# MLP quantisation without the two clipping passes, one statistics pass ahead of Mamba, and the step preparation on another function: a decoder of two blocks

**Trace summary.** How to read it: one execution, slowest core, us unless ns; L and a number is a source line. 1 busy time by engine, 2 the same in 40 slices (tenths; PEclk the granted TensorE clock), 3 DMA queues, 4 the chain that set the end, 5 groups by cost and what they waited for, 6 DMA issues and landing times.

```text
span 2859.1 us, 38541 instructions
## 1 busy us (share of the span) xinstructions
PE 2422.2 (85%) x14522; PEld 1327.3 (46%) x14522; DVE 1844.1 (64%) x2493; ACT 1765.5 (62%) x3461; POOL 1051.8 (37%) x813
## 2 busy tenths in 40 slices
PE   4888898889887798988988779898898877989889
PEld 2553545552454354554245435355425543545542
DVE  4575969653457696965345769696534576969643
ACT  2444969568344495956834459595673445959557
POOL 0001838533100192942410019294250002929415
PEclk9999998999899999999989989999998998989999
DMA  6000101003100010100400001010040000101003
GB/s 190 8 1 15 38 23 38 15 8 107 31 8 1 15 45 15 45 8 8 122 17 8 1 16 45 15 45 8 8 122 9 1 1 16 45 16 45 8 23 108
DMA packets 45860, 93.02 MB, mean 33 GB/s; under 512 B 9687, under 2 KB 27486, under 8 KB 45662
## 3 DMA queue, kind: packets, MB, share of 16 engines
q1 hardware_dynamic: 43486, 88.30, 9.9%
q10 hardware_dynamic: 2176, 2.10, 0.2%
HBM read 86.97 MB, written 3.41 MB: 32 GB/s over the span
## 4 chain that ended last, share of the span: by engine, by line
PE 54%; DVE 19%; issue 10%; ACT 10%; POOL 6%; DMA 1%; SPq 0%; DVEq 0%; POOLq 0%; ACTq 0%
PE ps L1474 16%; PE ps L1468 8%; POOL region L496 5%; ACT region L583 4%; PE ps L1290 4%; PE ps L1307 4%; PE ps L1203 4%; DVE region L870 3%; PE ps L1322 3%; PE ps L1190 3%; DVE region L1028 2%; PE ps L1195 2%; PE ps L1231 2%; DVE stats L818 2%; PE ps L1419 1%
## 5 line engine op out<-in xcount | busy, mean ns | idle before, releaser
L453 POOL TENSOR_TENSOR rstd<-var_eps,minus_half 128x2 f32<-128x2 f32 x72 | 53.1, 738 | 1099.9 <-DVE var_eps L829 973.5
L481 POOL TENSOR_TENSOR region<-region 128x512 f32<-128x512 f32 x256 | 327.2, 1287 | 239.6 <-DVE region L1077 233.1
L681 ACT ACTIVATE region<-region,small 128x510 f32<-128x510 f32 x512 | 368.5, 720 | 43.9 <-DVE region L1077 16.5
L1468 PEld LDWEIGHTS ps<-ident,region 128*128 128x128 f32 x1920 | 246.8, 145 | 290.7 <-issue 224.1
L583 ACT ACTIVATE region<-ps,region 128x256 f32<-128x256 f32 (+1 forms) x512 | 222.0, 446 | 198.9 <-DVE region L870 198.9
L689 ACT ACTIVATE region<-region 128x512 f32<-128x512 f32 x480 | 337.1, 707 | 0.3
L1077 DVE TENSOR_TENSOR_SCAN region<-region,ps 128x512 f32<-128x512 f32 x256 | 312.5, 1221 | 24.4 <-ACT region L681 6.3
L1468 PE MATMUL ps<-ident,region 128*128 128x128 f32 x1920 | 296.0, 279 | 37.8 <-ACT region L689 37.8
L723 ACT ACTIVATE region<-ps,small 128x1024 f32<-128x1024 f32 x256 | 271.3, 1111 | 58.9 <-PE ps L1506 58.9
L1307 PE MATMUL ps<-ident,region 128*128 128x128 f32 x1408 | 213.5, 298 | 110.4 <-ACT region L583 60.8
L1474 PE MATMUL ps<-region,ident 128*128 128x512 f32 x512 | 268.7, 610 | 0.0
(11 more groups left out here) (218 smaller groups left out, 4397.3 us busy)
## 6 DMA issues: line engine op xcount, KB each, us to landing
region<-c_dram SPq DMA_DIRECT2D x64, 512.0 KB, 3.7
region<-gates_dram SPq DMA_DIRECT2D x256, 128.0 KB, 2.8
ctx_in<-in_ctx SPq DMA_DIRECT2D x8, 256.0 KB, 3.2
x_in<-in_x SPq DMA_DIRECT2D x8, 256.0 KB, 2.9
w_in<-in_inT SPq DMA_DIRECT2D x2, 1024.0 KB, 6.7
mask_in<-in_mask SPq DMA_DIRECT2D x8, 256.0 KB, 2.8
side<-in_side SPq DMA_DIRECT2D x8, 256.0 KB, 2.7
out<-x ACTq DMA_DIRECT2D x8, 256.0 KB, 2.2
```

Source lines behind the costliest of these rows:

```text
L481: pool.tensor_tensor(h_of[p % HB], h_of[p % HB], c_bc[n // NC % 2][:, n % NC, :], ALU.mult)\
L681: actv.activation(dA[:, p % 2, :].rearrange("p (g t) -> p g t", g=PAIR)[:, :, 1:], delta[:, m, :].rearrange("p (g t) -> p g t", g=PAIR)[:, ...
L1468: ins = pe.transpose(ps[:, BU_BANK + q % 4, of(0, tt)], buT[n % 2][:, tt, m * P:(m + 1) * P], ident[:])
```

**Starting point.**

| what | us |
|---|---|
| median of 3 runs | 2859.96 |
| profiled execution, its own time | 2860.91 |
| span of the profile | 2859.1 |
| busy in the span: TensorE (PE) / VectorE (DVE) / ScalarE (ACT) / GpSimd (POOL) | 2422.2 / 1844.1 / 1765.5 / 1051.8 |
| mean granted TensorE clock, share of full speed | 0.942 |

**Task.**

```python
def act_quant(x):
    scale = 127.0 / jnp.clip(jnp.max(jnp.abs(x), axis=-1, keepdims=True), 1e-05)
    return jnp.clip(jnp.round(x * scale), -128, 127) / scale
# MLP: act_quant, w1, depthwise convolution of 3 taps, silu, act_quant, w2
def rmsnorm(x, w):
    return x * jax.lax.rsqrt(jnp.mean(x * x, axis=-1, keepdims=True) + EPS) * w
def mamba_block(x, Wi, bi, cw, cb, Wx, Wdt, bdt, A_log, D, Wo, bo, dt_rank, n):
    xr = x @ Wi.T + bi
    xs, res = jnp.split(xr, 2, axis=-1)
    xs = depthwise_conv1d(jnp.swapaxes(xs, 1, 2), cw, cb)
    xs = jax.nn.silu(jnp.swapaxes(xs, 1, 2))
    dlt, B, C = jnp.split(xs @ Wx.T, [dt_rank, dt_rank + n], axis=-1)
    delta = jax.nn.softplus(dlt @ Wdt.T + bdt)
    y = selective_scan(xs, delta, -jnp.exp(A_log), B, C, D)
    return (y * jax.nn.silu(res)) @ Wo.T + bo
h = x                                  # x is a layernorm of the residual rows
for i in range(2):
    h = h + mamba_block(rmsnorm(h, norm_w[i]), ...)
```

**Patch.**

1. MLP quantisations: the clipping passes go. The rounded f32 rows are turned by TensorE as they are, with the large constant still in them, and the copy out of PSUM takes it off and writes bf16. The inverse scale is made by one operation fewer, the four diagonal tiles move from VectorE to ScalarE. For the hidden tiles all of this overlaps by one more step, with 12 filler products in place of 20 and three times 6.
2. Ahead of the first Mamba layer one pass of statistics serves both norms (the RMS of a normalised row follows from its variance); the rows `h_res` are made after the turning.
3. In both Mamba layers all four gate projections come early, and the 4 times 3 fillers ahead of the x projection and the 4 times 1 between the dt products go (4 come after dt). Softplus becomes max(z, 0) - ln(0.5 + 0.5 |tanh(z / 2)|): 4 tanh and 4 ln, the table loads at named places. Three of the four delta times xs move from VectorE to GpSimd, and the order on VectorE and ScalarE up to the first scans changes.

The names, buffers and the setup of new constants are left out of the diff; it goes by engine: GpSimd, ScalarE, VectorE, TensorE.

```diff
+        pool.wait_ge(sem["var_ready"], 2 * 3 + 2 * p + 1)
+        pool.tensor_tensor(rstd_both[:, two], var_both[:, two], minus_half[:, two], ALU.pow)\
+            .then_inc(sem["rstd_ready"], 1)
+    pool.wait_ge(sem["var_ready"], 2 * 3 + 4)
+    pool.tensor_tensor(rstd[:], var_eps[:], minus_half[:], ALU.pow).then_inc(sem["rstd_ready"], 2)
     for l in range(2):
-        power(4 + l)
+        if l == 1:
+            power(4 + l)
...
+        for m in range(1, DT):
+            pool.wait_ge(sem["delta_ready"], DT * l + m + 1)
+            pool.wait_ge(sem["xs_ready"], DT * l + m + 1)
+            pool.tensor_tensor(du[:, m, :], delta[:, m, :], xs[:, m, :], ALU.mult)\
+                .then_inc(sem["du_rest"], 1)
...
+        actv.wait_ge(sem["q_back_ready"], 1)
+        for t in range(TT):
+            actv.activation(diag[:, t, :], ident[:], ACT.Copy, scale=q_back[:, t:t + 1])\
+                .then_inc(sem["diag_ready"], 1)
         actv.wait_ge(sem["q8T_ps"], 1)
-        actv.activation(q8T.rearrange("p k t -> p (k t)"), ps[:, 6, :].bitcast(BF16),
-                        ACT.Copy).then_inc(sem["q8T_sb"], 1)
+        actv.activation(q8T[:, 0, :], ps[:, 6, :], ACT.Identity, bias=minus_magic[:, 0:1])\
+            .then_inc(sem["q8T_sb"], 1)
         actv.wait_ge(sem["back_ps"], 1)
-        actv.activation(back_rows, ps[:, 7, :], ACT.Copy, scale=unquant[:, 0:1])\
+        actv.activation(back_rows, ps[:, 4, :], ACT.Copy, scale=unquant[:, 0:1])\
             .then_inc(sem["back_sb"], 1)
...
                 actv.activation(q8hT[(t - 1) % 2].rearrange("p m t -> p (m t)"),
-                                ps[:, 4 + (t - 1) % 2, :].bitcast(BF16), ACT.Copy)\
+                                ps[:, 4:6, :].rearrange("p a b -> p (a b)"), ACT.Identity,
+                                bias=minus_magic[:, 0:1])\
                     .then_inc(sem["q8hT_sb"], 1)
...
-        for m in range(EARLY_Z):
+        for m in range(DT):
             actv.wait_ge(sem["in_ps"], 2 * DT * l + DT + m + 1)
             actv.activation(gate_res[:, m, :], ps[:, m, :], ACT.Silu,
                             bias=b_in[l][:, DT + m:DT + m + 1]).then_inc(sem["gate_ready"], 1)
             conv_silu(m)
-        for m in range(EARLY_Z, DT):
-            conv_silu(m)
-        load_exp_table()
...
-            actv.activation(delta[:, m, :], ps[:, m, :], ACT.Identity, bias=b_dt[l][:, m:m + 1])\
-                .then_inc(sem["z_sb"], 1)
+            actv.activation(xp[:, m, :], ps[:, m, :], ACT.Tanh, scale=0.5, bias=b_dt_half[l][:, m:m + 1])\
+                .then_inc(sem["tanh_ready"], 1)
+        load_table(ACT.Ln, 0)
+        for m in range(DT):
+            actv.wait_ge(sem["abs_ready"], DT * l + m + 1)
+            actv.wait_ge(sem["relu_ready"], DT * l + m + 1)
+            actv.activation(ps[:, m, :], xp[:, m, :], ACT.Ln, scale=0.5, bias=halves_bias[:, 0:1])\
+                .then_inc(sem["ln_ready"], 1)
+        load_table(ACT.Exp, 1)
         actv.wait_ge(sem["bT_ps"], l + 1)
         actv.activation(bT.rearrange("p t n -> p (t n)"), ps[:, B_BANK + 1, 0:TT * 2 * NS], ACT.Copy)\
             .then_inc(sem["bT_sb"], 1)
-        for m in range(DT):
-            actv.wait_ge(sem["abs_ready"], DT * l + m + 1)
-            ins = actv.activation(xp[:, m, :], xp[:, m, :], ACT.Exp, scale=-1.0)
-        in_order(ins)
-        for m in range(DT):
-            actv.activation(xp[:, m, :], xp[:, m, :], ACT.Ln, bias=ones[:, 0:1]).then_inc(sem["ln_ready"], 1)
...
+        for m in range(DT - 1):
+            decays(m)
+            turned(m)
+        turned(DT - 1)
         actv.wait_ge(sem["duT_sb"], DT * (l + 1))
         actv.wait_ge(sem["bT_sb"], l + 1)
-        for tt in range(TT):
-            inputs(1, tt)
+        inputs(1, 0)
+        inputs(1, 1)
+        decays(DT - 1)
+        inputs(1, 2)
+        inputs(1, 3)
...
-        in_order(dve.reciprocal(q_scale, absmax))
-        in_order(dve.tensor_scalar(q_scale, q_scale, 127.0, None, ALU.mult))
+        in_order(dve.tensor_scalar(q_back, absmax, 1e-5, 1.0 / 127.0, ALU.max, ALU.mult))
...
         for t in range(TT):
-            mark(dve.tensor_scalar(xn[:, t, :], xn[:, t, :], q_scale[:, t:t + 1], ROUND, ALU.mult, ALU.add))
-        in_order()
-        in_order(dve.tensor_scalar(xn[:], xn[:], ROUND, -128.0, ALU.subtract, ALU.max))
-        dve.tensor_scalar(q8, xn[:], 127.0, None, ALU.min).then_inc(sem["q8_ready"], 1)
-        in_order(dve.reciprocal(q_back, q_scale))
-        for t in range(TT):
-            dve.tensor_scalar(diag[:, t, :], ident[:], q_back[:, t:t + 1], None, ALU.mult)\
-                .then_inc(sem["diag_ready"], 1)
+            dve.tensor_scalar(xn[:, t, :], xn[:, t, :], q_scale[:, t:t + 1], ROUND, ALU.mult, ALU.add)\
+                .then_inc(sem["q8_ready"], 1)
+        dve.wait_ge(sem["q8T_ps"], 2)
...
-                in_order(dve.tensor_scalar(absmax[:, one], absmax[:, one], 1e-5, None, ALU.max))
-                in_order(dve.reciprocal(q_scale[:, one], absmax[:, one]))
-                dve.tensor_scalar(q_scale[:, one], q_scale[:, one], 127.0, None, ALU.mult)\
-                    .then_inc(sem["scale2_ready"], 1)
+                in_order(dve.tensor_scalar(q_back[:, one], absmax[:, one], 1e-5, 1.0 / 127.0, ALU.max, ALU.mult))
+                dve.reciprocal(q_scale[:, one], q_back[:, one]).then_inc(sem["scale2_ready"], 1)
                 dve.wait_ge(sem["scale2_ready"], t + 1)
-                in_order(dve.reciprocal(q_back[:, one], q_scale[:, one]))
                 in_order(dve.tensor_scalar(q_back[:, one], q_back[:, one], unquant[:, 1:2], None, ALU.mult))
...
-            if 1 <= t <= TT:
-                j = t - 1
-                dve.wait_ge(sem["rounded_ready"], t)
-                if j >= 2:
-                    dve.wait_ge(sem["q8hT_ps"], j - 1)
-                in_order(dve.tensor_scalar(rounded[j % 2], rounded[j % 2], ROUND, -128.0, ALU.subtract, ALU.max))
-                dve.tensor_scalar(q8h[j % 2], rounded[j % 2], 127.0, None, ALU.min)\
-                    .then_inc(sem["q8h_ready"], 1)
             if t >= 2:
                 j = t - 2
                 dve.wait_ge(sem["down_ps"], j + 1)
-                in_order(dve.scalar_tensor_tensor(out=x[:, j, :], in0=ps[:, 6 + j % 2, 0:D],
-                                                  scalar=q_back[:, j:j + 1], in1=x[:, j, :],
-                                                  op0=ALU.mult, op1=ALU.add))
+                dve.scalar_tensor_tensor(out=x[:, j, :], in0=ps[:, 6 + j % 2, 0:D],
+                                         scalar=q_back[:, j:j + 1], in1=x[:, j, :],
+                                         op0=ALU.mult, op1=ALU.add).then_inc(sem["down_added"], 1)
+        dve.wait_ge(sem["down_added"], TT)
...
+        for p in range(2):
+            two = slice(2 * p, 2 * p + 2)
+            for t in (2 * p, 2 * p + 1):
+                ins = dve.bn_stats(stats[:, t, :], x[:, t, :])
+            in_order(ins)
+            for t in (2 * p, 2 * p + 1):
+                ins = dve.bn_aggr(mean_var[:, t, :], stats[:, t, :])
+            in_order(ins)
+            dve.tensor_scalar(var_both[:, two], mean_var[:, two, 1], 1.0 + EPS, EPS * EPS, ALU.mult, ALU.add)\
+                .then_inc(sem["var_ready"], 1)
+            dve.tensor_scalar(var_eps[:, two], mean_var[:, two, 1], EPS, None, ALU.add)\
+                .then_inc(sem["var_ready"], 1)
+        for t in range(TT):
+            if t % 2 == 0:
+                dve.wait_ge(sem["rstd_ready"], 2 * 3 + t // 2 + 1)
+            dve.tensor_scalar(xn[:, t, :], x[:, t, :], mean_var[:, t, 0:1], rstd_both[:, t:t + 1],
+                              ALU.subtract, ALU.mult).then_inc(sem["xn_ready"], 1)
...
     def mamba(l):
-        norm(4 + l, h_res, rms=True, add=None if l == 0 else (2, h_res))
-        flip_out(5 + l, norm_w[l])
+        if l == 0:
+            norm_twice()
+            flip_out(5, norm_w[0])
+            for t in range(TT):
+                if t == 0:
+                    dve.wait_ge(sem["rstd_ready"], 2 * 3 + 4)
+                dve.tensor_scalar(h_res[:, t, :], x[:, t, :], mean_var[:, t, 0:1], rstd[:, t:t + 1],
+                                  ALU.subtract, ALU.mult).then_inc(sem["xn_ready"], 1)
+        else:
+            norm(5, h_res, rms=True, add=(2, h_res))
+            flip_out(6, norm_w[1])
...
         for m in range(DT):
-            dve.wait_ge(sem["z_sb"], DT * l + m + 1)
...
+            dve.wait_ge(sem["tanh_ready"], DT * l + m + 1)
+            dve.scalar_tensor_tensor(out=xp[:, m, :], in0=xp[:, m, :], scalar=-1.0, in1=xp[:, m, :],
                                      op0=ALU.mult, op1=ALU.max).then_inc(sem["abs_ready"], 1)
-
-        for m in range(EARLY_Z, DT):
-            dve.wait_ge(sem["in_ps"], 2 * DT * l + DT + m + 1)
-            dve.tensor_scalar(gate_res[:, m, :], ps[:, m, :], b_in[l][:, DT + m:DT + m + 1], None, ALU.add)\
-                .then_inc(sem["late_z_sb"], 1)
+        for m in range(DT):
```

(153 more changed lines are left out.)

9 lines of the change are left out of this document (removed).

**Outcome.** The edit saved 4.3% of the run time.

The changed kernel takes 2738.63 us (median of 4 runs, 2733.92 to 2742.74) against 2860.36 us before: ratio 0.9574, 95% interval 0.9557 to 0.959, so 121.7 us less. The prediction was 2767 us, range 2735 to 2805.

What follows compares the result with a forecast made beforehand. A chain hopping between engines bounds the stretches ahead of a scan loop full on TensorE; 2.3 + 7 + 4 + 10 = 23.3 us a turn, 93 us in four turns, gives 2767 us, range 2735 to 2805.

Steps and rivals of the forecast that it cites:

- the norms: From the last sum to the turning, 8.6 us: the second statistics pass and the write of h_res leave, -4 us a turn.
- the input quantisation: MLP, largest value to first use of scaled rows, 7.44 us: work leaves the chain, a longer turning enters, about -2.3 us.
- the hidden one: MLP's hidden quantisation, 23.9 us for four tiles: clipping and half the tiny steps go, about 16.5 us remain, -7 us.
- The 6.5 us: Each Mamba layer, first to fifth scan, 13.15 us: exps, late gates and three delta products move, fifth scan 6.5 us earlier.
- the term for the fillers: Each Mamba layer: without 16 fillers and late projections bridging the convolution wait, TensorE's clock is lower, giving back 1.5 us.
- The strongest other side: Scan loop: fewer fillers, half clock for some 25 of 84 us, adds 24 us a turn, about 2870 us; slower: 0.03.

**Why the prediction was right, and a quarter too small.**

**Right: the stretches between the engines, and that they add up.** The prediction said that the scan loop is full on TensorE and only starts earlier, and that the chains of the MLP, the norms and the preparation of the scan set the time. So it was: over the launch the loop went from 638.75 to 640.91 us, while the other stretches gave all of the 121.7 us. With the changed MLP alone the kernel before became 43.2 us faster, as much as the traces of the full change show for the MLP (43.6 us).

**Main cause of the measured outcome.** Less waiting on the chains ahead of the scan loop: Mamba's preparation gave 63.5 us (from the last silu of the convolution to the fifth scan, 241.98 to 178.51 us over eight layers), the MLP's two quantisations 43.6 us, and the norms, with one pass of statistics in place of two, 16.4 us. The norms' share is read from the two traces; it was not run alone.

**MLP and norms: sized well.** Predicted were 2.3 us a turn for the input quantisation, 7 for the hidden one and 4 for the norms; measured 2.66, 8.24 and 4.11. For the changed hidden quantisation the prediction named 16.5 us, set by ScalarE and TensorE, without its sum. Counted from the turning ahead of the first largest value it took 16.47 us in the second turn, with ScalarE busy for 8.94 us and TensorE for 12.69 us; how the two make 16.5 the prediction does not say, so the closeness is in part luck. Counted from the first largest value itself, the hidden quantisation gave 7.4 us in two of the four turns and 9.1 us in the other two, where the kernel before took 25.18 us in place of 23.50; the changed kernel took 16.10 in all four. In each turn of the kernel before the granted clock fell once in this stretch in spite of its fillers. In the first two turns it fell at the start, under the 20 fillers (0.81 from 921 to 930 us in the second turn), and no largest value or sum came later for it. In the other two it fell ahead of the fourth tile (0.79 from 1648 to 1656 us in the third turn), and there the six fillers took 2.62 us in place of 1.46 and the down product before them 1.61 in place of 1.05.

**Mamba: the step that failed.** The prediction took 6.5 us a layer off the way to the fifth scan, and then gave back 1.5 us a layer "for a lower TensorE clock", because fillers no longer bridge the wait for the convolution: 5 us a layer. Measured: 7.9 us a layer; 2.9 us a layer make 23 of the 28 us by which the prediction was too high. The 6.5 us, named without a sum, were close: from the last read of dt to the fifth scan a layer takes 16.00 us in place of 22.29. What failed is the term for the fillers, in size and in sign. They stood on the chain, which the prediction put at nothing: from the last silu to the last read of dt a layer takes 6.31 us in place of 7.96, mostly because the dt products now follow each other every 0.86 us and not every 1.38 us. And the 1.5 us for the clock were not lost.

The clock did not fall over the convolution. Between the last silu and the last read of dt it was granted in full in all eight layers of both kernels, and in the changed kernel it stayed at 1.00 while the convolution was awaited, since the gate projections, all early now, and right behind them the x projection kept TensorE at work. It falls behind dt, while softplus is made, and there it had fallen in the kernel before as well, with all its fillers and late projections: 0.50 to 0.58 from the first to the fifth scan in its eight layers. Windows of the second turn (stretch, length, busy PE, PEld, DVE, ACT, POOL, clock, DMA share, GB/s), first the kernel before on the way to the fifth scan, then the changed kernel at the convolution and on the way to the fifth scan:

```profile
992.00:996.00 4.00, 0.87 (x4) 0.71 (x4) 3.93 (x5) 0.72 (x1) 1.56 (x1) 0.50 0.00 0
996.00:1000.00 4.00, 2.47 (x10) 1.43 (x8) 3.93 (x6) 2.12 (x4) 0.33 (x1) 0.50 0.00 0
1000.00:1003.60 3.60, 0.00 (x0) 0.00 (x1) 3.21 (x4) 3.57 (x7) 2.45 (x3) 0.50 0.00 0
```

```profile
927.00:930.50 3.50, 3.36 (x8) 0.98 (x6) 2.71 (x4) 1.84 (x3) 0.00 (x0) 1.00 0.00 0
...
947.20:951.00 3.80, 0.00 (x0) 0.00 (x0) 3.27 (x4) 3.77 (x7) 2.44 (x2) 0.50 0.00 0
```

With the 16 fillers put back into the changed kernel (and the 4 behind dt taken out) it took 2767.74 us, 29.1 us more. Three fillers and one x projection then alternate without a wait on TensorE, the last read of dt comes 3.86 us later a layer, and the way from there to the fifth scan is only 0.18 us a layer shorter. Even the layers whose clock was about 0.7 there took 7.92 to 8.36 us from the first to the fifth scan, against 8.38 us at 0.50: TensorE works only half of that stretch, and the chain hardly notices. The in-projection took no longer in sum than before (132.67 us to the last silu against 132.80), though 14 fillers and not 30 stood ahead of it in the first layer of each turn.

The Trainium skill (page "TensorE: Matmul & The Clock Gate", section "What's actually happening") tells of a gate that halves TensorE's clock when it has been little busy, down to 1.2 GHz. The trace agrees: behind 4.2 us without a product (938.4 to 942.6 us of the changed kernel) the granted clock reads 0.50. A reader who sizes a change by that rule alone would put fillers back; here that cost 29.1 us.

**What made the 6.28 us a layer between dt and the fifth scan.** The prediction named fewer exps, the late gates and GpSimd's products together. Taken back one at a time from the changed kernel: exp and ln in place of the tanh form cost 10.3 us a launch, the three products delta times xs on VectorE 9.1 us. Neither is the main part. With VectorE's order alone (all four deltas and products ahead of the first scan) the kernel before became 3.2 us faster in the median of ten runs (ratio 0.9988, interval up to 1.0); in the one that was traced the way from the last read of dt to the fifth scan was 10.1 us shorter over the launch. With that order, early gates and no fillers it became 30.0 us faster; in its trace the stretch up to the last read of dt is 12.4 us shorter and the stretch from there to the fifth scan 18.2 us. The chain of waits of the kernel before shows what had to go:

```profile
998.37 1.23 DVE region L1077
...
1000.31 0.59 ACT region L695
1000.92 2.57 ACT region L689 x4
1003.63 1.94 PE ps L1468 x8
```

Second scan, ScalarE's last copy, the four inputs, the turning for the fifth scan: VectorE made three deltas and products between its first and second scan, and everything behind waited for that second scan. In the changed kernel the chain runs through GpSimd's products instead:

```profile
942.18 1.18 POOL region L487
...
943.41 2.52 POOL region L487 x2
...
945.98 1.13 PE ps L1502 x4
...
947.13 0.60 ACT region L713
...
949.70 1.23 ACT region L707 x2
...
951.07 1.94 PE ps L1514 x8
```

The second scan is no longer on it. Of Mamba's 63.5 us, 30.6 are thus shown for order, early gates and missing fillers together (by the trace of that run), and 19.4 for the tanh form and GpSimd's products, as taken back singly. About 13.5 us remain; ScalarE's new order (the last copy and two inputs ahead of the fourth decay) and the way the parts help each other are the candidates. They weren't run alone, so this share stays open.

**The strongest other side, TensorE at half clock for some 25 us of each loop,** did not come: the loop's window reads 0.97 before and after. In the second turn's first layer TensorE enters the loop at 0.50 in both kernels, and is granted in full again some 5.5 us later.

**What to carry to other kernels.**

A filler product is worth only what its clock returns on the chain behind it: ask first whether the engine would have waited at that place, whether the next stretch is bound by that engine, and whether the clock there is held up at all by the fillers that you have. An order on one engine pays when the other engines' programs, which wait in their own order for buffers that it frees, are moved along with it; here the order alone gave 3.2 us a launch (10.1 us in the traced run's stretch to the fifth scan), and 30.0 us (18.2 in that stretch) once the late gates and the fillers were out of the way too. Parts of a change that lie behind one another in time can be sized one by one and added up: the MLP alone gave 43.2 us, where the trace of the whole change shows 43.6.

**What the runs showed of the hardware.**

A table load of ScalarE takes 1.28 us. It starts 0.02 us behind the last tanh, and the next function starts 0.01 us behind it, in the changed kernel's timeline:

```profile
936.84 1.28 ACT L647 ACT_TABLE_LOAD   x1
938.13 0.20 ACT L647 ACTIVATE scratch<-ones 128x1 f32<-128x1 f32 x1
938.30 2.67 ACT L683 ACTIVATE ps<-region,halves_bias 128x512 f32<-128x512 f32 x4
940.98 1.28 ACT L647 ACT_TABLE_LOAD   x1
```

The Trainium skill (page "ScalarE: Activation LUTs", section "What ACT_TABLE_LOAD costs") gives about 1283 ns for the load, which agrees, and some 1380 ns of draining beside it, which these lines do not show. The tanh that follows the silus of the gates starts with no load between them, so between the convolution and the scan the change pays two loads a layer, where the kernel before paid three (at L628, L671 and L681). VectorE's product of two SBUF tensors took 1.64 us in place of 0.69 while GpSimd was at its first piece (L1051 and L481 of the kernel before); GpSimd's took 1.56 in place of 1.27 there.
